# Second-layer rows made per expert tile and scattered; transposes inside the projections; work moved between engines in the lookup

## What was changed

1. Layer 0, routing: the row scattered for a token grows from 256 to 516 numbers: the normalised row, the raw row, three scalars and the token's number. The blank rows written first grow alike; they are made at the kernel's start. Two small sigmoid and softmax factors are worked out earlier in the block. There are 39 expert tiles instead of 40.
2. Experts: the loops are unrolled. The bias `b2` is loaded broadcast over 128 partitions and added by VectorE, in place of a one-row matmul. Gate, residual and second normalisation run for each tile, and the result (516 numbers: x1, its normalised row, its factor) is scattered by GpSimd to its token's row, one scatter at a time. `l0_combine`, `l1_normalise` and `l1_gain` are gone.
3. Projections: the rows come straight from DRAM; their transposes are done between the value products; the unit rows are scaled by ScalarE between the key and query steps, and transposed after them.
4. Lookup: the conversion of the keys goes from VectorE to ScalarE; the key differences, the final gate and residual and `best - best[0]` go from VectorE to GpSimd; two fills are placed where VectorE waited for its own result; the similarities are cut in parts between the picks; one wait is split in two.

The core of the diff:

```diff
-ET = NT + E
+ET = NT + E - 1
+SORTED = 2 * C + 4
+FACTOR, KEPT = 2 * C, 2 * C + 4
...
             for i in range(NT):
                 nc.gpsimd.indirect_dma_start(
                     out=d["sorted_x"], out_offset=bass.IndirectOffsetOnAxis(ap=m.place[:, i:i + 1], axis=0),
-                    in_=m.xh[:, i, :], in_offset=None).then_inc(scattered, 16)
+                    in_=m.rows[:, i, :], in_offset=None).then_inc(scattered, 16)
...
-                    sp.dma_start(b2[b][:, :], d["b2"][bass.ds(e, 1), :]).then_inc(loaded[b], 16)
+                sp.dma_start(b2[b][:, :], d["b2"][bass.ds(e, 1), :].broadcast_to([P, C])).then_inc(w_in[b], 16)
...
-                mm(ps_y[b % 2][:, 0:C], m.ones[0:1, :], b2[b][0:1, :], start=True, stop=False)
...
+            def gate_input(j):
+                vec.wait_ge(down, j + 1)
+                nc.vector.tensor_tensor(y[j % 3][:, :], ps_y[j % 2][:, 0:C], b2[j % B][:, :], ALU.add).then_inc(copied, 1)
+                vec.wait_ge(copied, j + 1)
+                nc.vector.scalar_tensor_tensor(y[j % 3][:, :], y[j % 3][:, :], scalar(j, PULL), xs[j % R][:, 0:C],
+                                               ALU.mult, ALU.add).then_inc(given, 1)
...
+            def residual(j):
+                out = rows[j % S]
+                vec.wait_ge(gated, j + 1)
...
+                ch.link(nc.vector.tensor_tensor(y[j % 3][:, :], y[j % 3][:, :], m.agv[:, :], ALU.mult))
+                nc.vector.scalar_tensor_tensor(out[:, 0:C], y[j % 3][:, :], scalar(j, TOKEN), xs[j % R][:, C:2 * C],
+                                               ALU.mult, ALU.add).then_inc(made, 1)
+                vec.wait_ge(made, j + 1)
+                ch.link(nc.vector.bn_stats(stats[:, j % S, :], out[:, 0:C]))
+                nc.vector.bn_aggr(mv[:, j % S, :], stats[:, j % S, :]).then_inc(var_given, 1)
+
+            def normalise(j):
+                out = rows[j % S]
+                vec.wait_ge(sd_given, j + 1)
+                ch.link(nc.vector.reciprocal(one(r1, j), one(sd, j)))
+                ch.link(nc.vector.tensor_tensor(one(half, j), mv[:, j % S, 1:2], one(r1, j), ALU.mult))
+                nc.vector.tensor_tensor(one(v2, j), one(half, j), one(r1, j), ALU.mult).then_inc(v2_given, 1)
+                nc.vector.tensor_scalar(out[:, C:2 * C], out[:, 0:C], mv[:, j % S, 0:1], one(r1, j),
+                                        ALU.subtract, ALU.mult).then_inc(xn_made, 1)
...
+            for j in range(ET + 3):          # VectorE, expert block
+                if j + 1 < ET:
+                    relu(j + 1)
+                if j + 2 < ET:
+                    shift(j + 2)
+                if 1 <= j <= ET:
+                    residual(j - 1)
+                if 2 <= j <= ET + 1:
+                    normalise(j - 2)
+                if 3 <= j:
+                    unit(j - 3)
+                if j < ET:
+                    gate_input(j)
...
+            for j in range(ET + 3):          # ScalarE, expert block
+                if 1 <= j <= ET:
+                    gate(j - 1)              # Silu
+                if j + 1 < ET:
+                    relu(j + 1)
+                if 2 <= j <= ET + 1:
+                    deviation(j - 2)         # Sqrt
+                if 3 <= j:
+                    norm(j - 3)              # Sqrt
...
+        def _(pool):                         # GpSimd, expert block
+            for j in range(ET):
...
+                if j:
+                    pool.wait_ge(stored, 16 * j)
+                nc.gpsimd.indirect_dma_start(
+                    out=d["rows1"], out_offset=bass.IndirectOffsetOnAxis(
+                        ap=number[:, j % S:j % S + 1], axis=0),
+                    in_=rows[j % S][:, :], in_offset=None
+                ).then_inc(stored, 16)
...
+            for g in range(TG):              # SyncE, projections
+                sp.dma_start(m.held[:, 4 * g:4 * g + 4, :], kept_rows[:, 4 * g:4 * g + 4, C:2 * C]).then_inc(m.rows_in[g], 16)
...
+            for g in range(2):               # TensorE, projections
+                turn(g)
+            pe.wait_ge(w_in, 16 * W_LOADS)
+            for g in range(TG):
+                values(2 * g)
+                values(2 * g + 1)
+                if g + 2 < TG:
+                    turn(g + 2)
...
+            for g in range(TG):
+                turn_unit(g)
...
@@ lookup, TensorE @@
-                if ahead:
-                    sims(i + 1)
...
                     pick(i - 2, 0, 2)
+                if ahead:
+                    sims(i + 1, 0, 2)
+                if finish:
+                    pick(i - 2, 2, 3)
+                if ahead:
+                    sims(i + 1, 2, 3)
+                if finish:
+                    pick(i - 2, 3, 4)
...
@@ lookup, ScalarE @@
+                    wait(act, c_val, i, 1)
+                    nc.scalar.copy(key[:, :, 1:, :].rearrange("p s a h -> p s h a"),
+                                   idx[:, :, :].rearrange("p (s h) a -> p s h a", s=2)).then_inc(c_key.sem, 1)
...
@@ lookup, GpSimd @@
+                    nc.gpsimd.tensor_tensor(s1[:, :], s1[:, :], gate[:, :], ALU.mult).then_inc(c_fin.sem, 1)
+                    wait(pool, c_fin, i - 3, 1)
+                    nc.gpsimd.tensor_tensor(x1[:, :], x1[:, :], s1[:, :], ALU.add).then_inc(c_fin.sem, 1)
+                if keys:
+                    wait(pool, c_key, i, 1)
+                    nc.gpsimd.tensor_tensor(rise[:, :, :, :], key[:, :, 1:, :], key[:, :, 0:TOP, :],
+                                            ALU.subtract).then_inc(c_rise.sem, 1)
...
+                    nc.gpsimd.tensor_tensor(e[:, :, :], best[:, :, :], best[:, :, 0:1].broadcast_to([P, PH, TOP]),
+                                            ALU.subtract).then_inc(c_below.sem, 1)
...
@@ lookup, VectorE @@
-                gated()
-                ch.start(v.tensor_copy(key[:, :, 1:, :].rearrange("p s a h -> p s h a"),
-                                       idx[:, :, :].rearrange("p (s h) a -> p s h a", s=2)))
...
-                v.tensor_tensor(rise[:, :, :, :], key[:, :, 1:, :], key[:, :, 0:TOP, :],
-                                ALU.subtract).then_inc(c_rise.sem, 1)
-                added()
...
                     last = v.max(out=best[:, h, 8:16], in_=cand[:, h, :])
-                ch.link(last)
+                ch.start(last)
+                fill(0)
+                ch.wait()
...
-                v.tensor_tensor(e[:, :, :], best[:, :, :], best[:, :, 0:1].broadcast_to([P, PH, TOP]), ALU.subtract)
```

More of the change, by code:

```diff
@@ L66, in sem, with l0_normalise @@
         return self.sems.enter_context(self.nc.semaphore(name))
[L68 to L82, removed]
+def l0_normalise(nc, mem, d, m):
     t = Memory(nc, mem.sems)
-    G = 4
+    G = L0_GROUPS
     T = NT // G
[L88 to L98, removed]
+    raw, xn, second = m.rows[:, :, C:2 * C], m.xn, m.rows[:, :, 0:C]
+    stats, mv = t.sb("x_stats", [P, NT, 6]), t.sb("x_mv", [P, NT, 2])
+    sd, r1 = t.sb("x_sd", [P, NT]), t.sb("x_r1", [P, NT])
+    v2, half = t.sb("x_v2", [P, NT]), t.sb("x_half", [P, NT])
+    sd2, r2 = m.rows[:, :, SCALE], m.r2
+    more_in, made = mem.sem("more_in"), mem.sem("constants_made")
+    v1_given, sd1_given = mem.sem("variance"), mem.sem("deviation")
+    v2_given, sd2_given = mem.sem("variance2"), mem.sem("deviation2")
+    factors, done, chain = mem.sem("row_factors"), mem.sem("second_done"), mem.sem("normalise_chain")
+    source = d["x"].rearrange("(t p) c -> p t c", p=P)
     part = lambda g: slice(g * T, (g + 1) * T)
@@ L451, in _ @@
         def _(sp):
[L452 to L456, removed]
+            for k in range(0, ET, BLANK):
+                n = min(BLANK, ET - k)
+                sp.dma_start(d["sorted_x"][k * P:(k + n) * P, :].rearrange("(p r) c -> p r c", p=P),
+                             m.blank[:, 0:n, :]).then_inc(blanked, 16)
+            sp.wait_ge(blanked, 16 * BLANKS)
         @block.gpsimd
@@ L474, in l0_experts @@
     t = Memory(nc, mem.sems)
-    B = 4
-    xs = [t.sb(f"xs{b}", [P, C]) for b in range(B)]
+    B, R, S = 4, 6, 6
+    xs = [t.sb(f"xs{b}", [P, SORTED]) for b in range(R)]
     w1 = [t.sb(f"w1{b}", [P, CC, F]) for b in range(B)]
@@ L493, in l0_experts @@
     down, copied = mem.sem("output_summed"), mem.sem("output_copied")
-    LOADS = 5
-    steps = ET // B
-    def tile(i, b):
-        return i * B + b, b % B
-    def run(eng, step):
-        with eng.Fori(0, steps - 1) as i:
-            for b in range(B):
-                step(i, b, B)
-        for b in range(B):
-            step(steps - 1, b, B - 1 - b)
+    given, gated, made = mem.sem("gate_in"), mem.sem("gate_out"), mem.sem("x1_made")
+    var_given, sd_given = mem.sem("x1_variance"), mem.sem("x1_deviation")
+    v2_given, sd2_given = mem.sem("x1_variance2"), mem.sem("x1_norm")
+    xn_made, r2_given = mem.sem("xn1_made"), mem.sem("x1_factor")
+    numbered, chain = mem.sem("token_numbers_copied"), mem.sem("expert_chain")
+    LOADS = 4
+    scalar = lambda j, k: xs[j % R][:, k:k + 1]
```

(103 more changed lines are left out.)

498 lines of the change are left out of this document (231 added, 267 removed).

## The computation

```python
xn = _layernorm(x)
s = agent_tok * agent_v[:, None, :]          # from q, k, v of xn
mu, var = mean(xn), var(xn); xhat = (xn - mu) * rsqrt(var + 1e-5)
h = relu((xhat * ln_g[e] + ln_b[e]) @ w1[e].T + b1[e])     # e = argmax(xn @ centroids.T)
y = xn + h @ w2[e].T + b2[e];  a = sigmoid(xn @ centroids[e])
g = silu(a * y + (1 - a) * xn)
x = x + s * g                                # called x1 here
xn = _layernorm(x)
s = _L1_attn_ref(xn, Wq, bq, Wk, bk, Wv, bv, Wo, bo)
g = silu(_L1_ffn_ref(xn, gamma, wq, keys, table_down, table_up))   # root-mean-square norm, top-16 lookup
x = x + s * g
```

## Where the time went without the edit

| | |
|---|---|
| time, median of 3 | 4233.48 us |
| time of the profiled execution | 4247.95 us |
| its span | 4246.3 us |
| TensorE busy | 3734.1 us (88%) |
| VectorE busy | 3295.5 us (78%) |
| ScalarE busy | 2047.2 us (48%) |
| GpSimd busy | 102.4 us (2%) |
| mean granted TensorE clock | 0.91 |

### Its profile

The page is one execution under the profiler, slowest core; times in us unless marked ns, Lnnn a source line. Parts: engine busy times, 40 slices in busy tenths (PEclk is TensorE's granted clock), DMA queues, the critical chain, the costliest instruction groups (busy, mean ns, idle before and its releaser), DMA issues. The chain is left out here.

```text
span 4246.3 us, 91745 instructions
## 1 busy us (share of the span) xinstructions
PE 3734.1 (88%) x36173; PEld 2446.2 (58%) x36173; DVE 3295.5 (78%) x10883; ACT 2047.2 (48%) x2306; POOL 102.4 (2%) x140
## 2 busy tenths in 40 slices
PE   5899718999999999999999984888888888888889
PEld 4688615334333333333333344877778877778778
DVE  4122364888888888888888529999999999999994
ACT  2011122377877787878787723333333333333331
POOL 0200110000000000000000000000000000000000
PEclk8799859699999999999999976899989999988889
DMA  2477643101010101010100030000000000000000
GB/s 105 172 296 294 220 156 107 49 1 18 1 18 1 18 1 18 1 18 1 18 1 1 1 129 7 13 12 12 12 12 12 12 12 12 12 14 16 14 10 11
DMA packets 94896, 196.00 MB, mean 46 GB/s; under 512 B 15976, under 2 KB 75664, under 8 KB 81552
## 3 DMA queue, kind: packets, MB, share of 16 engines
q1 hardware_dynamic: 84016, 166.63, 12.5%
q0 software_dynamic: 4608, 12.59, 0.9%
q10 hardware_dynamic: 6048, 13.63, 0.9%
HBM read 152.97 MB, written 39.85 MB: 45 GB/s over the span
## 5 line engine op out<-in xcount | busy, mean ns | idle before, releaser
L1085 DVE TENSOR_REDUCE mxc<-sq 128x1 f32<-128x512 f32 (+3 forms) x2304 | 1397.8, 642 | 241.9 <-PE sq L1140 141.7
L1007 ACT ACTIVATE pT<-st,abias_pair 128x1024 f32<-128x1024 f32 (+1 forms) x1152 | 1224.0, 1067 | 355.1 <-PE st L1158 211.7
L1140 PE MATMUL sq<-ka,qa 54*128 54x512 f16 (+3 forms) x2304 | 827.3, 377 | 28.6 <-DVE mxc L1085 19.0
L1158 PE MATMUL st<-qa,ka 54*128 54x512 f16 (+1 forms) x2304 | 787.8, 379 | 19.1 <-ACT pT L1007 18.1
L1185 PE MATMUL o<-pT,vpair 128*32 128x256 f32 x8704 | 709.3, 398 | 3.3 <-ACT o_sb L1023 2.8
L1158 PEld LDWEIGHTS st<-qa,ka 54*128 54x128 f16 x2304 | 202.4, 93 | 587.5 <-issue 459.7
L1620 PE MATMUL ps_up<-arena,G 128*128 128x256 f32 x2048 | 478.3, 397 | 25.1 <-DVE G L1797 25.1
L1579 PE MATMUL ps_down<-xh_t,arena 128*128 128x128 f32 x4096 | 472.8, 277 | 5.3 <-ACT G L1646 5.3
L1579 PEld LDWEIGHTS ps_down<-xh_t,arena 128*128 128x128 f32 x4096 | 466.8, 193 | 12.7 <-ACT G L1646 11.1
L1620 PEld LDWEIGHTS ps_up<-arena,G 128*128 128x128 f32 x2048 | 407.0, 200 | 86.9 <-DVE G L1797 28.5
L1671 ACT ACT_TABLE_LOAD x32 | 41.1, 1283 | 637.1 <-PE ps_up L1620 637.0
(11 more groups left out here) (251 smaller groups left out, 4367.6 us busy)
## 6 DMA issues: line engine op xcount, KB each, us to landing
w<-in_w SPq DMA_DIRECT2D x80, 1024.0 KB
kq<-halves SPq DMA_DIRECT2D x8, 1024.0 KB, 3.9
ka<-kq SPq DMA_DIRECT2D x48, 128.0 KB
qa<-kq SPq DMA_DIRECT2D x48, 128.0 KB
sorted_x<-blank SPq DMA_DIRECT2D x5, 1024.0 KB, 9.0
xs<-sorted_x SPq DMA_DIRECT2D x40, 128.0 KB
sorted_y<-y ACTq DMA_DIRECT2D x40, 128.0 KB, 1.7
x_rows<-in_x SPq DMA_DIRECT2D x4, 1024.0 KB, 9.1
```

The source lines that it names most:

```text
L1007: nc.scalar.activation(pT[s % 4][:, :, q0:], st[:, s % 2, :, q0:], ACT.Exp, bias=abias[u][:, hd, kt:kt + 1]).then_inc(c_exp.sem, 1)
L1085: nc.vector.tensor_reduce(mxc[b % 2][:, hd, a, k:k + 1], sq[:, n % 2, 0:w], AXX, ALU.max).then_inc(c_max.sem, 1)
L1140: last = mm(sq[:, n % 2, 0:w], m.qa[uu][used, q:q + P], m.ka[uu][used, k * QB:k * QB + w], start=True, stop=(k < b))
L1158: last = mm(st[:, s % 2, j, q0:], m.ka[u][used, kt * P:(kt + 1) * P], m.qa[u][used, b * QB + q0:(b + 1) * QB], start=True, stop=(r < 0))
```

## Expected

It took TensorE to bound the expert block, with transfers close behind, and counted VectorE's relief in the lookup, where VectorE was busy 287.77 of 300 us. 98 - 17 + 8 + 18 - 5 + 74 = 176 us, so about 4058 us, range 4005 to 4125.

## Measured

Faster: a run takes 3.4% less time than it did.

The kernel after takes 4086.06 us (median of 4 runs, 4081.34 to 4091.43) against 4232.35 us (4230.04 to 4233.5): 146.3 us less, a ratio of 0.9655 with a 95% interval of 0.9639 to 0.9672. The forecast was 4058 us with a range of 4005 to 4125 us.

The account below looks back on a forecast made before the run.

Parts of the forecast that it names:

- The gap: Stretch from 503 to 638 us, between expert block and projections: about 37 of 135 us stay, so 98 us go.
- The tail of the last tiles with its scatters: After the expert block: tail of the last expert tiles and their last scatter, about 12 us left standing.
- The load of rows and weights: Ahead of the projections: loading normalised rows and weights takes about 25 us, at a rate like 280 GB/s.
- Given back at the projections: Projections: transposes between value products and unit rows' work after keys and queries cost 17 us.
- The value products with the transposes between them: Projections: transposes placed between the value products give back about 9 us.
- the unit rows' transposes and stores: After keys and queries, partly under the wait for the last key store: about 8 us given back.
- The expert block: Expert tiles, bound by TensorE: one tile fewer gains 8 us, the dropped bias matmuls 18 of 28 us.
- a warning that transfers would come close to the bound: Expert block: some 17% more bytes a tile bring transfers near the bound, so 18 of 28 us counted.
- The scatter and the blank rows: First scatter and blank rows double and cost about 5 us.
- The lookup: Lookup, 32 steps: 2.2 us a step off VectorE, perhaps 0.5 more, 0.4 back; about 74 us gained.
- TensorE's order: Lookup: the shorter TensorE queue, together with the filled waits, may give 0.5 us more a step.
- GpSimd beside VectorE: Lookup: GpSimd working beside VectorE may take back 0.4 us a step.

## Looking back

### Why the prediction was right, and which terms were off

**The main cause** of the 146 us: the gate, the residual, the second normalisation and the transposes no longer run as blocks of their own with TensorE idle. From the last expert product to the first value product the kernel took 136.6 us before and takes 39.8 us now. The blocks ahead of attention gain 87 us by the traces. The lookup gives most of the rest: the kernel before with the new lookup alone took 4174.1 us beside 4237.8 us, 64 us less, and 88 us more than the kernel after.

**The gap, forecast 98 us, measured 96.7 us.** Right in the sum, and by luck so close. That the moved work costs nothing where it went is shown: with gate, residual and normalisation left out of the expert block, that block took 317.4 instead of 319.8 us, and it varies by 5 us. But the two terms that I left standing in the gap were each mis-sized. The tail of the last tiles with its scatters was put at 12 us and took 20.6 us. The load of rows and weights was put at 25 us, at a rate like 280 GB/s, and took 19.3 us, mostly at 357 GB/s. The errors of 9 and 6 us nearly cancel. With the work per tile left out the tail took 7.8 us, so the chain of gate and square roots is 13 us of it.

**Given back at the projections, forecast 17 us, measured 17.9 us.** From the first value product to the first attention product: 97.5 us before, 115.4 us after. The value products with the transposes between them took 5.7 us more (forecast 9), and what stands behind them up to attention, the unit rows' transposes and stores among it, 12.2 us more (forecast 8). Here too the sum is better than its terms.

**The expert block, forecast 26 us, measured 6.9 us: the mis-sized term.** I took 8 us for the tile left out and 18 us of the 28 us of bias matmuls, with a warning that transfers would come close to the bound. They became it. Less work of TensorE in a tile and 17% more bytes made the DMA engines busy 0.90 to 0.97 at 308 to 368 GB/s in windows of 40 us from 215 to 455 us, before 0.75 at 280 GB/s. With a quarter of the weights' bytes left out from the fifth tile on, the block took 295.8 instead of 319.8 us. So the bytes cost 24 us, two thirds of the 36 us that one tile and the bias matmuls took before. The Trainium skill, "DMA: Bandwidth & Descriptors", section "Where 436 GB/s comes from", puts the memory's limit at about 358 GB/s for a core, as half of what two cores share. The trace does not bear it out as a limit here, where one core runs: the block's mean of 324 GB/s lies under it, but one window of 40 us (255 to 295 us) moved 368 GB/s. By that figure the 2.76 MB that a tile moves (two loads of 1024 KB, one of 258 KB and one of 128 KB, and 258 KB scattered) would take 7.7 us, an estimate from that page; a tile took 8.2 us (319.8 us for 39).

**The scatter and the blank rows, forecast 5 us, measured none.** The first expert product came 1.1 us earlier than before. The scatter, issued from 105 to 146 us, stands beside TensorE's attention sums of that block, which run to about 160 us.

**The lookup, forecast 74 us, measured 64 us, and for a partly wrong reason.** I added up what leaves VectorE, since it was busy 287.77 of 300 us, and gave TensorE's order no more than 0.5 us a step together with the filled waits. The runs say that the two hold each other. With VectorE relieved but the similarities in one piece ahead of the picks (the small products of 128x32 whose results VectorE multiplies into the activations `G`), the kernel took 4153.9 us, 68 us more than the kernel after. With the similarities divided but the moved operations back on VectorE, it took 4134.2 us, 48 us more. Part of these differences lies outside the lookup. In the lookup alone, by the traces, the losses are 50.0 us (a step of 51.2 us, against 51.3 us before) and 37.8 us (50.7 us). Together that is 87.8 us, more than the 63.6 us that all parts bring at once: either bound left in place keeps most of the time. A busy share of 96% on one engine and 88% on the other, with waits between them in every step, is not one bound with room beside it. That the forecast came near is partly luck: TensorE's new order, which I had priced at next to nothing, was made at once with the moves, and without it most of the gain would have stayed away.

**What I had not counted on:** the granted clock. In the lookup it rose from 0.89 to 0.98, also with the old blocks ahead. With the similarities whole it was 0.86, and with the moved operations back on VectorE 0.95. Before, TensorE stood still for about 4.5 us in most steps ahead of a turn of 16 products, and in the step looked at the turn and the picks behind it ran at 1.2 GHz (0.50 of full clock from 2899.7 to 2905 us):

```profile
2899.72 0.29 PE L1610 MATMUL ps_turn<-pos,scaled 128*128 128x128 f16 x1 [4.45 <-DVE past L1774]
```

How much of the lookup's gain is the clock's was not separated from the order of work.

**GpSimd beside VectorE,** forecast at 0.4 us a step against the change: one comparison of VectorE, which starts with GpSimd's subtraction, takes 1477 ns instead of 1225 ns, 0.25 us a step. The Trainium skill, "GPSIMD Engine Reference", section "Specifications", says that GpSimd shares its memory ports with VectorE and contends with some of its instructions; this row agrees. In the step looked at GpSimd's gate and residual ran beside VectorE's search for the maxima, which did not change (212 ns against 211 ns). VectorE's largest operations (2284 ns against 2285 ns, 682 ns against 687 ns) did not change either, but no GpSimd operation stood beside them there.

The terms sum to 98 - 17 + 26 - 5 + 74 = 176 us forecast, and to 96.7 - 17.9 + 6.9 + 1.1 + 63.6 = 150.4 us in the traces, beside 146.3 us between the medians. The rest of the difference between the traces, 13.9 us, is the attention stretch, which varies.

### What to carry to other kernels

Look for stretches in which the busiest engine stands still while small blocks follow one another, and put their work on engines with room inside the long block beside them: here 97 us for nearly nothing. Work out first what that does to the bytes in the same time: here a block at 0.75 of its DMA engines had no room for less work of TensorE and 17% more bytes at once. And where two engines wait for each other in every step and both are near nine tenths busy, undo each part alone before one is called the bound.

### What the runs showed of the hardware

- The granted TensorE clock follows the order of work within a step of 50 us. With wide products (128x512) placed between groups of narrow ones (128x32, the picks) that wait for VectorE, the clock stays at 1.00 to 0.98 through the picks and reaches 0.89 only in the products behind them. With the same wide products ahead of the picks it is at 0.50, 1.2 GHz, from 2814 to 2822.7 us, and the last 15 products of the turn take 1.81 instead of 1.00 us. The Trainium skill, "TensorE: Matmul & The Clock Gate", section "Part 1: The HAM clock gate (the "warmup" mystery)", says that the clock is throttled unless activity releases it; the trace agrees so far as the clock fell behind picks that waited for VectorE. Over the whole lookup the placing alone moved the mean clock from 0.86 to 0.98, with nothing else in the kernel changed.
- The attention stretch took 1784 to 1788 us in three profiled executions and 1802 us in four, of kernels that do not differ there; the clock was 1.00 in the first and 0.55 to 0.61 in the second for 40 us near its end. A single profiled execution can carry these 15 us. Three runs of the kernel before lay within 3.5 us, and seven others over 22 us.
- Loads alone, with TensorE nearly idle, moved 357 GB/s over 12 us (518 to 530 us of the kernel after). In the expert block loads and scatters moved 324 GB/s with the DMA engines busy 0.90, and taking 19% of the bytes away there made the block 24 us shorter.
- ScalarE took 1337 ns for a conversion of 256 strided numbers a partition that took VectorE 737 ns; GpSimd took 728, 726, 616 and 389 ns for what took VectorE 425, 419, 292 and 292 ns.
